# A gated cross-attention and mixture-of-experts kernel: a GpSimd memset of 128x256 behind row transfers

## The edit

A buffer `unused` of 128x256 fp32 is set to zero by GpSimd behind 23 of the 32 row transfers, those that have no layer-norm operation of GpSimd behind them, and behind the first 31 of the 39 result transfers. Nothing reads the buffer. Each memset waits for the one before it.

```diff
+    PAUSED = FFN_TILES - 8
...
+        unused = sb("unused", [P, 256])
...
+        paused = sem("paused")
...
+            pauses = [0]
+
+            def pause():
+                if pauses[0]:
+                    pool.wait_ge(paused, pauses[0])
+                pauses[0] += 1
+                nc.gpsimd.memset(unused[:], 0.0).then_inc(paused, 1)
+
             pool.wait_ge(ids_ready, 1)
             for at in range(NG * GT):
                 g, t = divmod(at, GT)
...
                 if at in RSTD2_AT:
                     rstd2(RSTD2_AT[at])
+                elif at != RSTD1_AT and at not in NORM_AT:
+                    pause()
             for j in range(FFN_TILES):
                 scatter_tile(j)
+                if j < PAUSED:
+                    pause()
```

## The computation

```python
def _L0_ffn_ref(hidden_states, Wr, br, W1, W2):
    ...
    route = jax.nn.sigmoid(x @ Wr + br)
    max_prob = jnp.max(route, axis=1, keepdims=True)
    max_ind = jnp.argmax(route, axis=1)
    out = jnp.zeros_like(x)
    for e in range(n_experts):
        mask = (max_ind == e)[:, None].astype(x.dtype)
        y = jax.nn.gelu(x @ W1[e], approximate=False) @ W2[e]
        out = out + mask * y
    out = out * max_prob
    ...
x = x + jnp.tanh(g_xattn[0]) * _L0_xattn_ref(_layernorm(x, axis=-1), ctx_512, ctx_512, Wq, bq, Wk, bk, Wv, bv)
x = x + jnp.tanh(g_ffn[0]) * _L0_ffn_ref(_layernorm(x, axis=-1), Wr, br, W1, W2)
```

## Where the time went without the edit

| what | value |
|---|---|
| median of 3 runs | 140.88 us (140.59 to 141.93) |
| the profiled execution's own time | 140.96 us |
| its span, first to last instruction | 139.1 us |
| busy: PE, PEld, DVE, ACT, POOL | 126.6, 112.4, 82.5, 93.0, 97.3 us |
| chain that ended last, by engine | PE 69%, DVE 8%, POOL 8%, issue 7%, DMA 4% |
| PE busy from 83 to 121 us | 38.00 of 38.00 us |
| POOL busy from 83 to 121 us | 29.16 of 38.00 us |

### Profiler output for the unedited kernel

One profiled execution on the slowest core, in us unless ns is written; L12 is line 12 of the kernel. 1 busy time (PEld: TensorE's weight loads), 2 busy tenths in 40 slices (PEclk: granted clock), 3 DMA queues, 4 the chain that ended last, 5 costly groups with the idle time before them and its releaser, 6 DMA issues.

```text
span 139.1 us, 4110 instructions
## 1 busy us (share of the span) xinstructions
PE 126.6 (91%) x1191; PEld 112.4 (81%) x1191; DVE 82.5 (59%) x501; ACT 93.0 (67%) x213; POOL 97.3 (70%) x145
## 2 busy tenths in 40 slices
PE   5989999999999743999999999999999999999980
PEld 2757677658677631999898999999999999999970
DVE  1698999999899996783682793331343233323230
ACT  0548678667884455975797677886777877787410
POOL 7547988587888878747770477877777777755454
PEclk9999999999999975579999999999999999999999
DMA  3999999980011115115411442564311111111000
GB/s 112 226 258 274 292 369 322 292 229 30 19 44 39 62 42 136 39 42 111 126 61 49 104 107 76 139 170 119 96 63 47 50 47 38 38 42 42 15 0 0
DMA packets 20079, 15.18 MB, mean 109 GB/s; under 512 B 6606, under 2 KB 16978, under 8 KB 20058
## 3 DMA queue, kind: packets, MB, share of 16 engines
q1 hardware_dynamic: 17328, 10.59, 29.2%
q0 software_dynamic: 2272, 4.27, 9.1%
q10 hardware_dynamic: 458, 0.08, 0.3%
HBM read 10.12 MB, written 5.26 MB: 111 GB/s over the span
## 4 chain that ended last, share of the span: by engine, by line
PE 69%; DVE 8%; POOL 8%; issue 7%; DMA 4%; ACT 2%; ACTq 0%; SPq 0%; POOLq 0%; DVEq 0%
PE banks_o L1282 24%; PE banks_v L1273 14%; PE bank_q L1273 7%; PE bank_p L1273 6%; POOL scratch L425 5%; PE bank_x L1265 4%; PE bank_s L1145 3%; DMA scratch<-rows,row_at 3%; PE bank_q L1175 2%; PE bank_x L1168 2%; PE banks_o L1219 2%; DVE rows L713 1%; DMA tok<-scratch 1%; PE banks_v L1195 1%; POOL rows L421 1%
## 5 line engine op out<-in xcount | busy, mean ns | idle before, releaser
L425 POOL DMA_INDIRECT scratch<-rows,row_at x32 | 31.7, 989 | 15.4 <-DVE row_at L692 7.8
L1282 PE MATMUL banks_o<-w_sb,hT 128*128 x312 | 41.5, 277 | 0.4 <-issue 0.3
L1282 PEld LDWEIGHTS banks_o<-w_sb,hT 128*128 128x128 f32 x312 | 37.8, 192 | 0.9 <-issue 0.4
L935 DVE SCALAR_TENSOR_TENSOR tok<-banks_o,tok 128x128 f32<-128x128 f32 x39 | 13.6, 349 | 41.2 <-PE banks_o L1282 40.9
L486 ACT COPY w_now<-w_sb 128x512 f32 x39 | 23.7, 608 | 4.1 <-issue 3.0
L439 POOL DMA_INDIRECT out_dram<-tok x21 | 20.7, 984 | 6.4 <-issue 5.2
L439 POOL DMA_INDIRECT out_dram<-tok,token_at x18 | 17.7, 982 | 10.0 <-issue 5.5
L1273 PE MATMUL banks_v<-toknT,w_now 128*128 128x128 f32 x160 | 22.5, 287 | 0.0
L1273 PEld LDWEIGHTS banks_v<-toknT,w_now 128*128 128x128 f32 x160 | 20.9, 204 | 0.0
L544 ACT ACTIVATE tokn<-tok 128x128 f32<-128x128 f32 x39 | 18.9, 484 | 1.7 <-DMA tok<-scratch 1.7
L550 ACT ACTIVATE hT<-banks_v 128x512 f32<-128x512 f32 x20 | 11.9, 597 | 9.6 <-PE banks_v L1273 9.5
(11 more groups left out here) (172 smaller groups left out, 223.1 us busy)
## 6 DMA issues: line engine op xcount, KB each, us to landing
tok<-scratch SPq DMA_DIRECT2D x39, 66.0 KB, 2.0
x_all<-in_x_dram SPq DMA_DIRECT2D x8, 256.0 KB, 4.3
w_sb<-in_L_ffn_W_dram SPq DMA_DIRECT2D x1, 2048.0 KB, 10.6
ctx<-in_ctx_dram SPq DMA_DIRECT2D x8, 128.0 KB, 4.1
scratch<-pad_rows SPq DMA_DIRECT2D x1, 528.0 KB, 17.3
scratch<-rows,row_at POOLq DMA_INDIRECT x32, 2.6
out_dram<-tok POOLq DMA_INDIRECT x21
out_dram<-tok,token_at POOLq DMA_INDIRECT x18
```

What stands on the lines that cost most here:

```text
L425: nc.gpsimd.indirect_dma_start(out=scratch, out_offset=bass.IndirectOffsetOnAxis(ap=row_at[:, g * GT + t:g * GT + t + 1], axis=0), in_=row ...
L935: nc.vector.scalar_tensor_tensor(out=tok[j][:, 0:D], in0=y_ps[j % 2], scalar=tok[j][:, SCALE:TOKEN], in1=tok[j][:, 0:D], op0=ALU.mult, op1 ...
L1282: last = nc.tensor.matmul(y_ps[j % 2], hT[j % DEEP][:, c * P:(c + 1) * P], w2_sb[:, bass.ds(w_at[j] + c * D, D)], start=(c == 0), stop=(c ...
```

## A guess before measuring

The expert stage's start after stage 0's last scatter and GpSimd's in-order results were taken as bounds; 2 us TensorE delay plus 9.8 us of memsets less 4.5 us slack gave 7.3 us later, 148.2 us, between 145.2 and 150.4.

## On the chip

New time over old: 1.023, so slower.

The kernel with the memsets takes 143.24 us (median of 10 runs) against 140.33 us before (10 runs): a ratio of 1.023, with a 95% interval of 1.018 to 1.028. The execution profiled after took 144.14 us, with a span of 142.3 us (140.96 and 139.1 us before). The change made the kernel 2.9 us slower, where 7.3 us were forecast.

What follows compares the result with a forecast made beforehand.

Steps and rivals of the forecast that it cites:

- GpSimd, not TensorE, sets the end: End of the kernel: GpSimd's results end it, 7.3 us later; TensorE alone would end only 2 us later.
- 4.5 us of slack in the result queue: GpSimd's results: 38 periods of 1.29 us from 82.97 would end at 132.0; the last issue was at 136.44.
- 0.28 us for each memset: GpSimd between transfers: each 128x256 memset adds 0.28 us, not hidden in the 0.30 us of issue; 35 make 9.8 us.
- the example: Two GpSimd transfers with a 1.05 us operation between: 3.55 us, 1.05 more than two periods of 0.95+0.30.
- TensorE 2 us late: Expert stage: starts 1.1 us later, stage 1's scatters land 2.8 us later; TensorE's delay put at 2 us.
- the delay of the second stage's loads: Stage 1: six more memsets, scatters land 2.8 us later, and its load was only just in time.
- The other side: GpSimd's transfers: memset runs during the next descriptors' preparation, pace stays 1.29 us, time 141 us; within 1% given 0.04.

## Review

### Why the prediction was right in its mechanism and wrong in its size

The forecast was 7.3 us, as 2 us of delay of TensorE, plus 35 memsets of 0.28 us each on GpSimd, less 4.5 us of slack; 2.9 us were measured. Two terms of that sum were too large, the price of a memset above all.

The main cause of the 2.9 us: GpSimd issues the results in order, starts with them only behind the last row transfer, and has 35 memsets on that stretch that cost 0.19 us each, 6.6 us for 4.5 us of slack. With just those 35, and no memset before them, the kernel was slower by 1.54% (1.07 to 2.01), or 2.1 us; with all 54 by 2.3%. The remainder of about 0.8 us goes with the 19 memsets ahead of the last group: with those 19 and the four behind the last group's rows, and none behind a result, the kernel was slower by 0.42% (0.09 to 0.75), or 0.6 us.

Point by point:

- **GpSimd, not TensorE, sets the end: right.** After the change every result transfer stands at its minimal distance, and the last is issued 3.4 us after VectorE began its last sum; before it was 1.4.
- **4.5 us of slack in the result queue: right.** It is the last issue before (136.44) less the first (82.97) and 38 periods of 1.288 us. Memsets behind the first 16 results only (3.0 us on the queue) cost nothing, ratio 0.996, and the trace had 1.6 us left; behind 31 results (5.8 us) they cost 0.66%.
- **0.28 us for each memset: wrong, it is 0.19.** This is the step that failed most. The prediction took a memset to last 0.25 to 0.31 us and argued that none of it hides in the 0.30 us between two transfers, because a GpSimd operation of 1.05 us between two of them had made them 1.05 us longer. It lasts more, 0.35 us, but part of it does hide: the gap is 0.30 us from transfer to transfer, but 0.17 us behind a memset, which itself starts without a gap. Memsets of 0.14, 0.35 and 0.57 us cost 0.00, 0.19 and 0.40 us. In the example part was hidden too: the gaps round the operation were 0.02 and 0.19 us, 0.09 less than 0.30. But the transfer behind it took 1.03 us where others take 0.96, and that made up for it in a total over two periods. In the trace before, all nine row transfers behind the first that follow a layer-norm operation took 1.02 to 1.06 us; the row transfers behind memsets in the trace after took 0.96 or 0.97 (one 1.03). 35 x 0.09 is 3.2 us of the miss.
- **TensorE 2 us late: wrong, about 0.7.** Four memsets make the last row transfer of the first stage about 0.75 us late: it was 21.0 us behind the first row transfer before, and 21.7 after. About that much came through: the last group was placed 0.6 us later, and VectorE's last sum came 0.7 us later, both reckoned from the first row transfer. As traces of kernels alike up to there differ by 0.8 us, the 0.7 is rough. The prediction added the delay of the second stage's loads, which it said were only just in time. The last row transfer of that stage was indeed 1.9 us later on the same reckoning, but ScalarE's only wait for a tile load, before and after, is the 1.7 us at its very first tile. The loads were close to late, though: with the memsets behind row transfers alone ScalarE waited 0.8 us for the second stage's first tile, and with memsets of 128x512 it waited 1.3 us there and 1.6 us at the third stage's. So that step was wrong for this size of memset, not as a mechanism. It is 1.3 us of the miss.
- Put right, the sum is 0.7 + 35 x 0.19 - 4.5 = 2.9 us, as measured by the runs; the two traces, laid on each other at the first row transfer, have 2.7. That it meets the number to a tenth is luck, with a term as rough as the 0.7. Both wrong terms were too large against a slack that is taken off once, so a price that was half too high alone doubled the result (2.9 to 6.1). The low end of the range, 145.2 us, had no room for that.
- **The other side, that the memset would hide as a whole: it does for a 128x1 one** (ratio 0.997), and not for 128x256.

The Trainium skill, in "DMA: Bandwidth & Descriptors", section "SWDGE vs HWDGE vs iDMA", says that for DMAs issued from GpSimd a core of that engine computes the descriptors in software; that fits with GpSimd being busy for 0.95 to 1.06 us at each indirect transfer here (1.19 us at the first), though no trace shows what it does in that time. The Trainium skill's page "SBUF — State Buffer", section "Who interferes with whom", has a VectorE instruction with at most one input in SBUF, outside the modes that use two ports, not contend with GpSimd; the traces agree, as VectorE's sum (one input in PSUM, one in SBUF) took 349 ns in the mean before and 349 ns with the memsets beside it.

### What to carry to other kernels

An in-order queue that starts late can be the second-longest path of a kernel although its engine looks 70% busy: reckon first start + count x period, and compare it with the last issue, before adding anything to it. Price a small instruction between two such transfers from the gaps on both sides of it and from the transfers' own durations, term by term, and not from its duration or a longer total; the operations that already stood there had gaps of the same kind, but a longer transfer behind them, so only a trace with the memset itself gives its price. When the expected loss is a sum less a slack, put the uncertainty of each term on the remainder: the range must be wide in proportion to the terms, not to the difference.

### What the runs showed of the hardware

Between two indirect transfers of GpSimd that stand back to back the trace shows 0.30 us without work. With a memset between them it starts at once, and 0.16 to 0.19 us follow it. So a memset of up to 0.14 us is free there: with one of 128x1 behind each of 31 results the period stayed at 1.29 us. What fills the gap, the profile doesn't show.

From the last row transfer of the first stage (stage 0) to its landing the chains show 3.2 to 4.1 us from one execution to the next (4.08 before, 3.32 after, 3.19, 3.78 and 3.29 in three others), and 1.8 to 2.4 us for the load behind it, where both are on the chain. That spread, about 1 us, is as large as the delay that the row memsets brought, which is why single traces are a poor measure of it.
